# Slots of a mixture of experts handed out in two rounds, by halves of the tokens

### Which function is being tuned?

```python
x = x + _L0_attn_ref(_layernorm(x, axis=-1), ...)
x = x + _L0_xattn_ref(_layernorm(x, axis=-1), ctx_768, ...)
x = x + _L0_ffn_ref(_layernorm(x, axis=-1), ...)

def _L0_ffn_ref(x, Wr, Wg, Wu, Wd, Sg, Su, Sd):   # E = 16, K = 2, F = 128, FS = 256
    xf = x.reshape(T, d)
    shared = jax.nn.silu(xf @ Sg) * (xf @ Su) @ Sd
    probs = jax.nn.softmax(xf @ Wr, axis=-1)
    topk_p, topk_i = jax.lax.top_k(probs, K)
    cw = jnp.zeros((T, n_exp), x.dtype).at[jnp.arange(T)[:, None], topk_i].add(topk_p)
    def step(acc, ew):
        wg, wu, wd, c = ew
        y = jax.nn.silu(xf @ wg) * (xf @ wu) @ wd
        return (acc + y * c[:, None], None)
    routed, _ = jax.lax.scan(step, jnp.zeros_like(xf), (Wg, Wu, Wd, cw.T))
    return (routed + shared).reshape(b, s, d)
```

### What does the change do?

Slots are given in two rounds. The first takes token tiles 0 to 7: their routers, choices, counts and places stand in the program order of the cross attention's last two blocks, and GpSimd scatters these 8 tiles for both choices. The second round takes tiles 8 to 15: its tokens first fill what room the first round left in each expert's tiles, and the rest get new tiles behind all of the first round's. Two shared-expert units, `gate_up(0, 0)` and `gate_up(1, 0)`, are issued before the cross attention's last products; all four units of the first two chunks come before the second counting. In the end stage, results are loaded, added and stored in six pieces (`PIECES`) instead of four; VectorE scales and adds in one operation by tile, save one piece that ScalarE scales; the exponentials of the weights are issued before the loads.

```diff
@@ TensorE @@
+        PIECES = (0, 1, 3, 7, 11, 15, 16)
+        APART = 3
@@
-                ct = ps[:, 7, 0:(TILES + 1) * E_ROUTED].rearrange("p (t e) -> p t e", e=E_ROUTED)
-                for t in range(TILES // 2 * g, TILES // 2 * (g + 1)):
-                    later = slice(0 if t == 0 else t, TILES + 1)
-                    nc.tensor.matmul(ct[:, later, :], ones_bf[:],
-                                     picked[:, t:t + 1, :].to_broadcast([P, TILES + 1 - t, E_ROUTED]),
-                                     start=(t == 0), stop=False)
-                if g == 1:
-                    nc.tensor.matmul(ct[:, 0:TILES, :], not_before[:], picked, start=False, stop=True).then_inc(s_count_ps, 1)
+                ct = ps[:, 6, count_cols].rearrange("p (g t e) -> p g t e", g=2, e=E_ROUTED)[:, g, :, :]
+                for t in range(HALF * (g + 1)):
+                    first = max(t - HALF * g, 0)
+                    nc.tensor.matmul(ct[:, first:, :], ones_bf[:],
+                                     picked[:, t:t + 1, :].to_broadcast([P, HALF + 1 - first, E_ROUTED]),
+                                     start=(t == 0), stop=False)
+                nc.tensor.matmul(ct[:, 0:HALF, :], not_before[:], picked[:, HALF * g:HALF * (g + 1), :],
+                                 start=False, stop=True).then_inc(s_count_ps, 1)
@@ in the loop over h of the cross attention @@
+                if h == NH:
+                    router(1)
                 if 0 <= h - 2 < NH:
                     cross_values(h - 2)
+                if h == NH - 1:
+                    expert_in(1)
+                if h == NH:
+                    router(2)
                 if 0 <= h < NH:
                     cross_queries(h)
...
+                if h == NH - 1:
+                    expert_in(2)
+                if h == NH:
+                    router(3)
...
+                if h == NH - 2:
+                    expert_in(0)
+                if h == NH - 1:
+                    expert_in(3)
+                    router(0)
                 if 0 <= h - 2 < NH:
                     cross_project(h - 2)
-            expert_in(0)
-            expert_in(1)
+            gate_up(0, 0)
+            counts(0)
             cross_values(NH - 1)
-            for h in range(2, 6):
-                expert_in(h)
-            router(0)
+            expert_in(4)
+            gate_up(1, 0)
             cross_project(NH - 1)
+            expert_in(5)
+            router(4)
+            router(5)
+            gate_up(0, 1)
             expert_in(6)
-            for h in range(1, 5):
-                router(h)
             expert_in(7)
-            for h in range(5, NH):
-                router(h)
-            gate_up(0, 0)
-            gate_up(1, 0)
-            counts(0)
+            router(6)
+            router(7)
+            gate_up(1, 1)
             counts(1)
-            gate_up(0, 1)
-            gate_up(1, 1)
             down(0)
@@ GpSimd @@
-            pool.wait_ge(s_n3v, 2)
             pool.wait_ge(s_zero, 17)
-            for r in range(TOPK):
-                pool.wait_ge(s_place, r + 1)
-                for t in range(TILES):
-                    n = TILES * r + t
-                    after(pool, s_scatter[n % 4], 16 * (n // 4))
-                    nc.gpsimd.indirect_dma_start(x_slots, bass.IndirectOffsetOnAxis(ap=place_i[:, r, t:t + 1], axis=0),
-                                                 xe[:, t, :], None).then_inc(s_scatter[n % 4], 16)
+            for g in range(2):
+                if g == 1:
+                    pool.wait_ge(s_n3v, 2)
+                for r in range(TOPK):
+                    pool.wait_ge(s_place, TOPK * g + r + 1)
+                    for t in range(HALF * g, HALF * (g + 1)):
+                        n = HALF * (TOPK * g + r) + t % HALF
+                        after(pool, s_scatter[n % 4], 16 * (n // 4))
+                        nc.gpsimd.indirect_dma_start(x_slots, bass.IndirectOffsetOnAxis(ap=place_i[:, r, t:t + 1], axis=0),
+                                                     xe[:, t, :], None).then_inc(s_scatter[n % 4], 16)
@@ ScalarE @@
+            bring_in(ACT.Silu, 5)
+            shared_silu(0, 0)
+            expert_in(4)
+            shared_silu(0, 1)
             bring_in(ACT.Sqrt, 4)
-            expert_in(0)
-            expert_in(1)
             half_root3(6)
-            for h in range(2, 7):
-                expert_in(h)
+            expert_in(5)
             half_root3(7)
+            expert_in(6)
             expert_in(7)
             bring_in(ACT.Silu, 5)
...
+            bring_in(ACT.Exp, 2)
+            act.wait_ge(s_dest, 3)
+            nc.scalar.activation(rexp, below, ACT.Exp).then_inc(s_rexp, 1)
+            nc.scalar.activation(wtop[:], wtop[:], ACT.Exp).then_inc(s_rexp, 1)
             for r in range(4):
                 act.wait_ge(s_yst[r], 16 * len(range(r, SLOT_TILES, 4)))
...
-            for c in range(NCHUNK):
-                for r in range(TOPK):
-                    act.wait_ge(s_ytok[r][c], 16)
-                    for t in range(CT * c, CT * (c + 1)):
-                        y = nc.scalar.mul(y_of[r][:, t, :], y_of[r][:, t, :], wtop[:, t, r:r + 1])
-                    y.then_inc(s_scaled, 1)
+            act.wait_ge(s_ytok[0][APART], 16)
+            for t in range(PIECES[APART], PIECES[APART + 1]):
+                y = nc.scalar.mul(y_of[0][:, t, :], y_of[0][:, t, :], wtop[:, t, 0:1])
+            y.then_inc(s_rexp, 1)
@@ VectorE: the new round-wise placing @@
+            def places(g):
+                ts = slice(HALF * g, HALF * (g + 1))
...
+                dve.wait_ge(s_count_ps, g + 1)
+                nc.vector.tensor_tensor(over, ct[:, HALF, :].unsqueeze(2).to_broadcast(square),
+                                        limit[:].unsqueeze(1).to_broadcast(square), ALU.is_gt)
+                if g == 1:
+                    nc.vector.tensor_tensor(mine[:, ts, :], ct[:, 0:HALF, :], by_tile(room), ALU.is_ge)
+                    nc.vector.tensor_tensor(place_of[:, ts, :], ct[:, 0:HALF, :], by_tile(start_slot), ALU.add)
+                nc.vector.drain()
+                nc.vector.tensor_reduce(ntiles[:, g, :], over, AX_X, ALU.add)
+                if g == 0:
+                    exclusive(ntiles[:, 0, :], start[:, 0, :])
...
+                else:
...
+                    exclusive(more[:], start[:, 1, :])
...
+                for r in range(TOPK):
+                    nc.vector.drain()
+                    nc.vector.tensor_tensor(mine[:, ts, :], place_of[:, ts, :], pick[r][:, ts, :], ALU.mult)
+                    nc.vector.drain()
+                    nc.vector.tensor_reduce(place[:, r, ts], mine[:, ts, :], AX_X, ALU.add)
+                    nc.vector.drain()
+                    nc.vector.tensor_copy(place_i[:, r, ts], place[:, r, ts]).then_inc(s_place, 1)
@@ VectorE: the order around the last blocks @@
+                if h == NH - 2:
+                    rstd3(4, 6)
+                    choices(0)
                 if h == NH - 1:
-                    rstd3(6, 7)
-                    normed3(6, 3)
+                    hidden(0, 0)
+                    places(0)
                 if h >= 0:
                     cross_add(h)
...
-            rstd3(7, 8)
+            hidden(0, 1)
+            rstd3(6, 8)
+            normed3(6, 4)
             normed3(7, 4)
-            choices(0)
+            place_parts(0)
+            hots(0, 4)
             choices(1)
-            hidden(0, 0)
...
             hidden(1, 0)
+            places(1)
             hidden(1, 1)
+            place_parts(1)
             accumulate(0)
-            some_hot(0)
+            hots(4, 12)
...
             accumulate(3)
-            some_hot(3)
...
+            hots(28, PAIRS)
+
+            ended_by(1, owner[:])
+            nc.vector.tensor_scalar(past[:], early_owner[:], float(E_ROUTED), -float(E_ROUTED), ALU.is_ge, ALU.mult)
+            nc.vector.tensor_tensor(owner[:], owner[:], early_owner[:], ALU.add)
@@ VectorE: the end @@
-            for c in range(NCHUNK):
+            for c in range(NPIECE):
                 for r in range(TOPK):
-                    dve.wait_ge(s_scaled, TOPK * c + r + 1)
+                    dve.wait_ge(s_ytok[r][c], 16)
...
+                        for t in range(PIECES[c], PIECES[c + 1]):
+                            added = nc.vector.scalar_tensor_tensor(out=resid[:, t, :], in0=y_of[r][:, t, :],
+                                                                   scalar=wtop[:, t, r:r + 1], in1=resid[:, t, :],
+                                                                   op0=ALU.mult, op1=ALU.add)
```

More of the change, by code:

```diff
@@ L239, in decoder_layer @@
         jidx = sb("jidx", [P, SLOT_TILES])
-        ntiles = sb("ntiles", [P, E_ROUTED])
-        start = sb("start", [P, E_ROUTED])
-        stop = sb("stop", [P, E_ROUTED])
+        ntiles = sb("ntiles", [P, 2, E_ROUTED])
+        more = sb("more", [P, E_ROUTED])
+        start = sb("start", [P, 2, E_ROUTED])
```

(182 more changed lines are left out.)

88 lines of the change are left out of this document (43 added, 45 removed).

### What did one profiled run look like?

The page is one execution under the profiler, slowest core; times in us unless marked ns, Lnnn a source line. Parts: engine busy times, 40 slices in busy tenths (PEclk is TensorE's granted clock), DMA queues, the critical chain, the costliest instruction groups (busy, mean ns, idle before and its releaser), DMA issues.

```text
span 637.1 us, 14135 instructions
## 1 busy us (share of the span) xinstructions
PE 563.7 (88%) x4542; PEld 306.6 (48%) x4543; DVE 369.8 (58%) x982; ACT 394.5 (62%) x556; POOL 213.1 (33%) x238
## 2 busy tenths in 40 slices
PE   3996999999999999999999999979989489999920
PEld 2452333333333333333366777658646366666610
DVE  5787555566565555555553688786464824444426
ACT  4487899999999999999943645444111023323327
POOL 4000791791089000000023242262057614444420
PEclk9997999999999999999998999999799879999975
DMA  9913344444444434343236300000013244444348
GB/s 254 381 53 70 74 74 75 77 77 76 77 76 74 74 72 74 72 74 73 56 88 201 111 2 3 1 1 2 1 66 109 91 120 128 125 131 124 109 162 275
DMA packets 53450, 60.19 MB, mean 94 GB/s; under 512 B 10625, under 2 KB 44546, under 8 KB 53410
## 3 DMA queue, kind: packets, MB, share of 16 engines
q1 hardware_dynamic: 47506, 47.24, 31.0%
q0 software_dynamic: 3792, 10.36, 4.5%
q10 hardware_dynamic: 2112, 2.10, 1.0%
HBM read 22.17 MB, written 18.61 MB: 64 GB/s over the span
## 4 chain that ended last, share of the span: by engine, by line
PE 75%; DVE 7%; POOL 6%; ACT 6%; issue 4%; DMA 1%; ACTq 0%; DVEq 0%; POOLq 0%; SPq 0%
PE ps L691 20%; PE ps L681 19%; PE ps L1061 8%; POOL x_slots L556 5%; PE ps L1076 3%; PE ps L733 2%; PE ps L902 2%; PE ps L834 2%; PE ps L700 2%; PE ps L1053 2%; PE ps L966 1%; DVE ftmp L1695 1%; PE ps L938 1%; PE ps L609 1%; PE ps L870 1%
## 5 line engine op out<-in xcount | busy, mean ns | idle before, releaser
L1551 DVE TENSOR_TENSOR ps<-ps,kstack 128x128 f32<-128x128 f32 (+3 forms) x256 | 123.8, 494 | 104.6 <-PE ps L681 104.3
L1207 ACT ACTIVATE pT<-ps 128x1024 f32<-128x1024 f32 x128 | 124.9, 1023 | 6.3 <-PE ps L681 3.1
L681 PE MATMUL ps<-qstack,kstack 96*128 96x512 bf16 x352 | 93.4, 389 | 4.5 <-issue 4.5
L691 PE MATMUL ps<-pT,vcur 128*32 128x256 f32 x1024 | 80.5, 387 | 0.0
L1207 ACT ACTIVATE xn<-ps 128x1024 f32<-128x1024 f32 x64 | 65.5, 1023 | 9.6 <-PE ps L681 8.5
L1207 ACT ACTIVATE xnT<-ps 128x1024 f32<-128x1024 f32 x64 | 65.2, 1019 | 0.2
L562 POOL DMA_INDIRECT y_tok<-ftmp,dest_i x47 | 44.9, 955 | 60.5 <-DVE ftmp L1916 59.9
L1061 PE MATMUL ps<-parts,xnT 128*128 x188 | 54.1, 413 | 6.0 <-issue 3.9
L681 PEld LDWEIGHTS ps<-qstack,kstack 96*128 96x128 bf16 x352 | 29.1, 98 | 54.8 <-issue 15.6
L1354 ACT ACTIVATE oT<-ps 128x128 f32<-128x128 f32 x47 | 13.0, 277 | 63.0 <-PE ps L1061 63.0
L538 POOL TENSOR_TENSOR resid<-resid,projb 128x512 f32<-128x512 f32 x8 | 10.1, 1267 | 123.0 <-DVE xn L1796 122.4
(11 more groups left out here) (285 smaller groups left out, 962.6 us busy)
## 6 DMA issues: line engine op xcount, KB each, us to landing
qstack<-parts SPq DMA_DIRECT2D x132, 64.0 KB, 2.3
x_slots<-wcur SPq DMA_DIRECT2D x1, 6016.0 KB, 20.8
kT<-x_slots SPq DMA_DIRECT2D x47, 128.0 KB, 2.1
kstack<-parts SPq DMA_DIRECT2D x132, 32.0 KB, 2.0
early<-parts SPq DMA_DIRECT2D x60, 64.0 KB, 2.3
resid<-in_x_dram SPq DMA_DIRECT2D x4, 512.0 KB, 5.5
parts<-in_L_ffn_Wg_dram SPq DMA_DIRECT2D x16, 128.0 KB, 2.3
parts<-in_L_ffn_Wu_dram SPq DMA_DIRECT2D x16, 128.0 KB, 2.2
```

Of the source, the lines that this page charges most:

```text
L681: nc.tensor.matmul(ps[:, score_bank(g3, kt) + g, :], kstack[g3][:, kt * P:(kt + 1) * P], qstack[g3][:, 1 - first, 512 * g:512 * (g + 1)], ...
L691: mm = nc.tensor.matmul(ps[2 * HD * g:2 * HD * (g + 1), 6 + r, 0:256], vcur[:, r, kt, :], pT_ring[kt % 4][:, 256 * g:256 * (g + 1)], start ...
L1207: nc.scalar.activation(pT_ring[kt % 4], two_banks(score_bank(g3, kt)).rearrange("p a n -> p (a n)"), ACT.Exp, bias=-SHIFT).then_inc(s_exp, 1)
L1551: nc.vector.tensor_tensor(blk, blk, within[:, side, 4 * P - n:] if side == 0 else within[:, side, 0:n], ALU.mult)\
```

### How long did it take before?

| | before |
|---|---|
| median of 3 runs | 639.02 us |
| lowest, highest | 635.18, 639.22 us |
| the profiled execution | 638.9 us |
| its span | 637.1 us |
| TensorE (PE) busy | 563.7 us, 88% of the span |
| VectorE (DVE) busy | 369.8 us, 58% |
| ScalarE (ACT) busy | 394.5 us, 62% |
| GpSimd (POOL) busy | 213.1 us, 33% |
| mean granted clock | 0.948 |

### Faster or slower?

New time over old: 0.978, so faster.

| | before | after |
|---|---|---|
| median of 10 runs | 635.05 us | 621.49 us |
| lowest, highest | 632.57, 639.22 us | 620.18, 623.80 us |
| the profiled execution | 638.9 us | 620.53 us |
| its span | 637.1 us | 618.8 us |
| mean granted clock | 0.948 | 0.965 |

The ratio of after to before is 0.978, with a 95% interval of 0.975 to 0.981: 13.6 us by the medians.

The account below looks back on a forecast made before the run. GpSimd's 32 scatters were taken to set the tiles' start, with the path then falling to TensorE and VectorE. Gains of 8 + 2 + 3 less 1 made 12 us, giving 627 us, range 619 to 636.

Parts of the forecast that it names:

- the 8 forecast: Start of the expert tiles: near 503 us, 8 us earlier, as early scatters leave the path and the shared expert ends sooner.
- the 5 us put on the first tiles' clock and on the end stage: Two gains: 2 us from a higher TensorE clock in the first tiles, 3 us from the reworked tail.
- The last sum of the shared expert at 497 instead of 501 us: Shared expert's end: four gate and up units over by the second counting, where two were, filling the cross attention's waits.
- Owners and destinations 6.3 us behind the last sum: Between shared expert and tiles: owners and destinations took 6.3 us behind the last sum, so tiles start near 503 us.
- Choosing and placing the first half, 1 us net: Cross attention's last two blocks: about 9 us of VectorE work now inside their chain, a loss of 1 us net.
- A better clock for the first tiles, 2 us: First expert tiles: shorter TensorE idle keeps the clock up, gaining another 2 us.
- Half of 3.57: First tiles' first eight matmuls: 3.57 us before, about half of that at the full clock.
- 3 us in the end stage: Tail: table load, softmax and ScalarE's scalings leave the path; 22 us of loads and stores limit the gain to 3 us.

### Why was the prediction right, and where its sizes were off?

**The outcome.** The forecast was 627 us in a range of 619 to 636, 12 us below the 639 then known; measured were 621.49 us against 635.05, a ratio of 0.978 (0.975 to 0.981). Direction, mechanism and range held. Against 635.05 the gain is 13.6 us. That 12 and 13.6 lie so close is partly luck: the start of the tiles gave 5 to 6 us more than the 8 forecast, and the 5 us put on the first tiles' clock and on the end stage came to about nothing. And of the 5.5 us between 627 and 621.49, 4.0 lie in the starting point: ten runs put the time before at 635.05 us, the first three at 639.02.

**The main cause.** The expert tiles start 14.3 us earlier (12.8 by a trace of the kernel before with the new end stage alone, a second look at the old front), and this takes both halves of the change: GpSimd's scatters of the first token half start early, and TensorE fills its waits at the cross attention's end with units of the shared expert (a unit is eight matmuls of its gate and up projections). Such times, called aligned here, are counted from the residual add of the first cross-attention block, which starts at 364.14 us in the trace before and at 360.25 in the one after. With everything new but the first scatter held until the second round's places are known, the kernel took 637.67 us, a ratio of 1.0025 to the kernel before: the tiles started at 507.81 us, after 19.31 us of idle TensorE. With the early scatters kept but the shared expert's first four units issued behind the last router, it took 631.18 us, a ratio of 0.9943. So early scatters without filled waits give 3.8 us, filled waits without early scatters give nothing, both together 13.6. The reason is visible in the profile before: the scatter path released the first tile at 510.96 us, and VectorE's owners and destinations, behind the shared expert, were ready at 507.25, only 3.7 us earlier; in the second look at the old front it was 1.0 us (503.59 and 504.57). While that second path stands as it was, no more can be had from the scatters. The 3.8 us hold a little of it too: with the early scatters alone VectorE's tables were ready 5.3 us behind the shared expert's last sum instead of 6.3.

**"The last sum of the shared expert at 497 instead of 501 us": right in kind, the step whose size failed.** It came 9.8 us earlier, not 4. At the second counting TensorE had done four gate and up units instead of two, at nearly the same aligned time (94.8 us; 95.3 before). Two units at full clock are 7.0 us. A stall of 2.58 us behind the counting became 0.35. The forecast spoke of filled waits alone. In the 50 us from 40 to 90 us behind the add, TensorE was idle for 2.8 us instead of 6.2, which is 3.4 of the 7.0. The rest fits the clock, 0.99 in this stretch instead of 0.87, which is an estimate: no run parts the two. Sixteen of these matmuls took 9.31 us at the cross attention's end before and take 7.03 where the clock is 1.00.

**"Owners and destinations 6.3 us behind the last sum": nearly right.** From the end of that sum (487.21 us) to the end of the destinations (492.50) it was 5.3 us. VectorE builds four pairs of its one-hot tables behind the sum, where it built eight.

**"Choosing and placing the first half, 1 us net": right in effect, by another account.** The last cross-attention add came 6.3 us later, aligned. It cost next to nothing, since three moved units, about 3.6 us each, ran in these waits, and the first of the second round's places were ready at nearly the same aligned time as the first of the only round before (101.1 and 100.7 us).

**"A better clock for the first tiles, 2 us": wrong.** TensorE still waits 3.59 us in front of them, the clock was 0.66 in 490 to 500, and the first eight matmuls took 3.29 us where they took 3.57. Half of 3.57 was also too low a price for the full clock, where four of these matmuls take 1.03 to 1.13 us. The whole tile stage gave 0.6 us.

**"3 us in the end stage": wrong, it gave nothing.** The new end stage put alone into the kernel before gave 635.20 us, a ratio of 0.9995 (0.9961 to 1.0028). The stage starts its arithmetic 3.2 us sooner behind the issue of the loads (2.3 instead of 5.5 us), but then VectorE waits 3.0 us for loads and 1.5 us for the piece that ScalarE scales. In 600 to 605 and 605 to 608 us the DMA engines move 348 and 349 GB/s at full share, so smaller first pieces only bring the waits forward. The Trainium skill, page "DMA: Bandwidth & Descriptors", section "Specifications", gives about 358 GB/s as the limit of one core's HBM traffic; this trace is near it with 348 and 349, and 361 in 605 to 610. In the second half of the stage VectorE sets the pace, and its 28 fused operations are not cheaper than what they replace: four of them take 1.67 us for 1024 columns, where ScalarE scaled four tiles in 1.6 to 1.7 us beside one VectorE sum of 1.22. The Trainium skill, page "VectorE: DVE Perf Modes", section "The TRN2 errata — SBUF-src ops pay a fixed extra latency per instruction", has (N + 151) / 0.96 ns for an fp32 `tensor_tensor` add of N columns, with a fixed cost for each instruction. By it, one sum of 1024 columns is 1224 ns; the trace agrees with 1.22 us. For the fused operation the section has no formula; an estimate by the same one is 4 x 424 ns = 1.70 us for four of 256 columns, and the trace has 1.67 us.

**What the clock is worth.** Held up without moved work, it bought nothing up to the last block's norm. With two spare units computed in the waits and thrown away, and the real units late, the clock was 1.00 and 0.69 in 70 to 80 and 80 to 90 us behind the add, where it was 0.61 and 0.50 without them, and the kernel took 634.48 us against 631.18. TensorE's slow matmuls there ended while VectorE, next in the chain, was still placing slots. Part of the 3.3 us is the spare unit ahead of the first counting: aligned, the counting came 1.3 us later, and so did the first tile. For the last transposes and routers, which took 1.38 and 2.19 us in the changed kernel and 1.97 and 3.60 us with the units late, the clock's share was not isolated; these 2.0 us are an upper estimate read off the two traces.

### What carries over to other kernels?

When an engine sits on the critical path with a long train of small transfers, look for the second path beside it before pricing a cure: what one cure can bring is about the distance between the two, here 3.7 us in one trace and 1.0 in another, of 13.6, and the second cure is worth nothing without the first. Independent work of a later stage belongs in the waits of an earlier one, placed by program order: here that was worth 9.7 us, while filling the same waits with spare work brought nothing. Before cutting an end stage's pieces finer or moving its arithmetic, see what each of its halves waits for: here the first half waited for loads at about 350 GB/s and the second for VectorE, which took 1.67 us for what ScalarE had done in 1.6 to 1.7, and the new stage gave nothing.

### What did the runs show of the hardware?

- The same code ran with and without a dip of TensorE's clock in mid-kernel. In 330 to 340 us it was 0.69 and 0.63 in the traced execution of the kernel before and 0.68 and 0.64 in that of the spare-unit kernel, and 1.00 in the five other traces. The first cross-attention add came at 364.1 us in those two and at 359.2 to 360.4 in the five. Differences of two traces are best read from a common point behind such a place.
- The clock drop can be put off without being avoided. With the spare units the clock was 1.00 in 70 to 80 us behind the first cross-attention add; then TensorE waited 3.18 us for the last norm, and 80 to 90 and 90 to 100 ran at 0.69 and 0.80. Without them these three stretches had 0.61, 0.50 and 0.86.
- With the units late, the order of two VectorE steps of 0.69 us and about 6.4 us moved the first tile by 5.7 us (508.24 to 502.51): TensorE no longer stalled for 3.79 us, and behind that stall its next eight matmuls had taken 5.37 us instead of about 3.6.
